# Single waits for the four parts of a product's moving operand, and new positions for a norm's steps between attention's steps

## The edit

`product` takes a third argument, a tally and a key; with it, TensorE waits for part i ahead of the three matmuls of part i, and no longer for part 3 ahead of the first. This is used for the products that read HA in projections, HM in the MLP's first layer, G in its second, and ZH and ZL in the last matrix (not for block 1's values, which wait for all of HA as before).

The four steps of a norm's final part, before at y, y + 0.01, y + 0.02 and y + 0.03, have lists of their own. The first three entries of a list run one step each, and the entry that stands fourth runs all that remains, at whatever position. Sorted by position, "a parts" thus runs one step at 0.01, one at 0.02, and all the rest at 0.03 (the entry at 0.997 finds nothing left); "m parts" runs one step at 0, one at 0.01, and the rest at 0.145; "a parts 0" starts at -0.073 and its last step comes at 0.449; "m parts 0" is as before. The residual's scaling "xb" in block 1's MLP moves from y + 0.4 to y + 0.515. Besides, some positions between units 16 and 112 change, the largest that of the second norm ahead of attention (22.012 to 24.462) and of the third (40.506 to 39.555).

```diff
--- before.py
+++ after.py
@@ -29,14 +29,14 @@
 LAG = 2
 
 PLACE = {
-    "up": [20.361, 37.774, 53.282, 69.2, 84.763, 103.509, 123.675, 150.322],
-    "up end": [35.49, 52.243, 66.359, 84.262, 100.699, 123.295, 147.706, 164.324],
+    "up": [20.358, 37.774, 53.282, 69.2, 84.763, 103.509, 123.675, 150.322],
+    "up end": [35.49, 52.243, 66.405, 84.262, 100.699, 123.295, 147.706, 163.582],
     "m norm": [17.582, 33.706, 50.292, 66.056, 81.912, 97.369, 120.398, 147.186],
-    "m final": [19.93, 35.985, 51.948, 68.347, 84.357, 99.748, 122.714, 149.477],
-    "a norm": [3.377, 20.163, 36.916, 52.263, 68.917, 84.488, 101.558, 116.342, 131.609, 150.183, 165.05],
-    "a final": [7.866, 22.012, 40.506, 55.564, 72.704, 88.512, 104.539, 119.432, 134.701, 153.576, 168.822],
+    "m final": [19.93, 35.985, 52.119, 68.347, 84.357, 99.967, 122.714, 149.477],
+    "a norm": [3.377, 20.163, 36.916, 52.263, 68.634, 84.488, 101.708, 116.342, 131.609, 150.183, 165.05],
+    "a final": [7.866, 24.462, 39.555, 55.564, 72.704, 88.512, 104.539, 119.432, 134.701, 153.576, 168.822],
     "trig": [3.589, 20.401, 35.517],
-    "out": [17.616, 33.486, 49.425, 65.605, 81.749, 97.151, 113.474, 129.833, 145.534, 161.755, 177.973, 191.6,
+    "out": [17.616, 33.486, 49.609, 65.605, 81.749, 97.151, 113.474, 129.833, 145.534, 161.755, 177.973, 191.6,
         194.901],
     "first": [137.43, 169.55, 179.31, 193.854, 198],
     "z norm": [141.577, 174.923, 183.064, 198.2, 202.6],
@@ -61,11 +61,15 @@
     "z stats": [-0.298, 0.784, 0.657, 1.406, 2.27],
     "z parts": [0.874, 2.977, 2.496, 0.743],
     "last step": [0.67, 1.463],
-    "a stats": [0.101, 1.202, 1.481, 1.791, 2.6],
+    "a stats": [0.101, 1.202, 1.42, 1.791, 2.61],
     "m stats": [-0.005, 1.086, 0.904, 1.25, 1.935],
+    "a parts": [0.997, 0.01, 0.02, 0.03],
+    "a parts 0": [0, -0.073, 0.02, 0.449],
+    "m parts": [0, 0.01, 1.323, 0.145],
+    "m parts 0": [0, 0.01, 0.02, 0.03],
     "down": [0.802],
     "start": [-14.853, 6, -2.831, -0.049],
-    "ada": [7.098, 23.049, 25.596, 28.55, 31.58, 34.773, 37.115, 40.064, 43.72, 46.196, 49.144],
+    "ada": [7.098, 23.077, 25.596, 29.324, 31.58, 34.532, 37.115, 40.064, 43.72, 46.196, 49.144],
 }
 
 COLS = {}
@@ -505,7 +509,7 @@
             i = ("a", *ORDER[k + 1])
             x, y = PLACE["a norm"][k], PLACE["a final"][k]
             self.over(self.stats(i), [x + z for z in (PLACE["a stats"] if centred(i) else (0, 0.65, 1.65))])
-            self.over(self.final(i), [y, y + 0.01, y + 0.02, y + 0.03])
+            self.over(self.final(i), [y + z for z in (PLACE["a parts"] if centred(i) else PLACE["a parts 0"])])
             if k + 1 < 4:
                 x = PLACE["trig"][k]
                 self.over(self.trig(k + 1), [x, x + 1.55, x + 2.75, x + 4.75])
@@ -519,9 +523,9 @@
         i = ("m", L, n)
         x, y = PLACE["m norm"][q], PLACE["m final"][q]
         self.over(self.stats(i), [x + z for z in (PLACE["m stats"] if L else (0.05, 0.65, 1.55))])
-        self.over(self.final(i), [y, y + 0.01, y + 0.02, y + 0.03])
+        self.over(self.final(i), [y + z for z in (PLACE["m parts"] if L else PLACE["m parts 0"])])
         if L == 1:
-            self.at(y + 0.4, self.add, "xb", n, 1)
+            self.at(y + PLACE["m parts"][3] + 0.37, self.add, "xb", n, 1)
         x = PLACE["up"][q]
         r = (PLACE["up end"][q] - x) / 4
         for c in range(4):
@@ -936,9 +940,13 @@
             return p_second.of(*second_before[x]) if x in second_before else (None, 0)
 
         def tensor(e):
-            def product(bank, parts):
+            def product(bank, parts, due=None):
+
+
                 last = len(parts) - 1
                 for i, (w, x) in enumerate(parts):
+                    if due is not None:
+                        e.wait_ge(*due[0].of(*due[1:], i))
                     e.matmul(bank, w[0], x[0], start=(i == 0), stop=False)
                     e.matmul(bank, w[0], x[1], start=False, stop=False)
                     m = e.matmul(bank, w[1], x[0], start=False, stop=(i == last))
@@ -1004,17 +1012,17 @@
                     if what == "k" and L == 2:
                         name = ("kv", 2, 0)
                         w, latent = piece(n, *name), piece(n, *LATENT)
-                        parts = [(part(w, 0, 128), latent)]
+                        parts, due = [(part(w, 0, 128), latent)], None
                         e.wait_ge(*d_ck.of(n))
                     else:
                         name = ("k" if what == "kd" else what, L, t)
                         w = piece(n, *name)
                         parts = [(part(w, 128 * c, 128 * c + 128), (HA[:, 0, c, :], HA[:, 1, c, :]))
                                  for c in range(4)]
-                        e.wait_ge(*d_nlo.of(("a", L, n), 3))
+                        due = d_nlo, ("a", L, n)
                     e.wait_ge(*ready(n, *name))
                     e.wait_ge(*dp.over(u))
-                    product(bank[:, :], parts).then_inc(*p_qkv.up(*k))
+                    product(bank[:, :], parts, due).then_inc(*p_qkv.up(*k))
                     uses(p_qkv, k, n, name)
                 elif kind == "ro2":
                     k, f, g, u = a
@@ -1137,14 +1145,13 @@
                 elif kind == "up":
                     q, c, j, us, f = a
                     L, n = divmod(q, 4)
-                    e.wait_ge(*d_nlo.of(("m", L, n), 3))
                     for x, u in enumerate(us):
                         name = (("gate", "up") if L == 0 else ("up",))[x], L, 4 * c + j
                         w = piece(n, *name)
                         e.wait_ge(*ready(n, *name))
                         e.wait_ge(*dp.over(u))
                         product(dp.buf(u)[:, :], [(part(w, 128 * kc, 128 * kc + 128), (HM[:, 0, kc, :], HM[:, 1, kc, :]))
-                                                  for kc in range(4)]).then_inc(*p_up.up(q, c, j, x))
+                                                  for kc in range(4)], (d_nlo, ("m", L, n))).then_inc(*p_up.up(q, c, j, x))
                         uses(p_up, (q, c, j, x), n, name)
                 elif kind == "down":
                     q, c, m, u = a
@@ -1152,11 +1159,10 @@
                     names = [("down", L, 4 * c + j) for j in range(4)]
                     for j in range(4):
                         e.wait_ge(*ready(n, *names[j]))
-                        e.wait_ge(*d_glo.of(q, c, j))
                     e.wait_ge(*dp.over(u))
                     product(dp.buf(u)[:, :], [(part(piece(n, *names[j]), 128 * m, 128 * m + 128),
                                                (G[:, j, 0, :], G[:, j, 1, :]))
-                                              for j in range(4)]).then_inc(*p_down.up(q, c, m))
+                                              for j in range(4)], (d_glo, q, c)).then_inc(*p_down.up(q, c, m))
                     uses(p_down, (q, c, m), n, *names)
                 elif kind == "first":
                     n, t, m, h, us = a
@@ -1188,10 +1194,9 @@
                     sp = span(h)
                     w = piece(n, "w3", 3, m)
                     e.wait_ge(*ready(n, "w3", 3, m))
-                    e.wait_ge(*d_nlo.of(("z", h, n), 3))
                     e.wait_ge(*dp.over(u))
                     product(dp.buf(u)[:, sp], [(part(w, 128 * c, 128 * c + 128), target(("z", h, n), c))
-                                               for c in range(4)]).then_inc(*p_last.up(n, m, h))
+                                               for c in range(4)], (d_nlo, ("z", h, n))).then_inc(*p_last.up(n, m, h))
                     uses(p_last, (n, m, h), n, ("w3", 3, m))
 
         def vector(e):
```

## The computation

```python
x = block0(x)  # adaptive RMS norm, 8-head attention with rope (one K/V head), RMS norm, silu(gate) * up, down
x = block1(x)  # adaptive layer norm, 16-head attention on unit q and k, layer norm, gelu MLP
x = block2(x)  # adaptive layer norm, latent K/V attention with a sparse mask
x = block3(x)  # 8 experts of 64 features (gelu), adaptive layer norm, silu, output matrix, residual

def ada_norm(x, t):                 # centred in blocks 1 and 2, plain mean square in block 0
    n = (x - mean(x)) * rsqrt(var(x) + eps)
    return n * (1 + scale(t)) + shift(t)
```

## Baseline

| | |
|---|---|
| median of 3 runs | 2081.14 us (2078.93 to 2084.55) |
| profiled execution | 2079.02 us, span 2077.1 us |
| TensorE matmuls busy | 1904.8 us (92%) |
| VectorE / ScalarE / GpSimd busy | 1114.6 (54%) / 1027.6 (49%) / 790.3 us (38%) |
| chain that ended last | PE 73%, DVE 12%, POOL 5%, ACT 5%, issue 4%, DMA 2% |
| mean granted TensorE clock | 0.965 of full speed |

### Its profile

How to read it: one execution, slowest core, us unless ns; L and a number is a source line. 1 busy time by engine, 2 the same in 40 slices (tenths; PEclk the granted TensorE clock), 3 DMA queues, 4 the chain that set the end, 5 groups by cost and what they waited for, 6 DMA issues and landing times.

```text
span 2077.1 us, 35268 instructions
## 1 busy us (share of the span) xinstructions
PE 1904.8 (92%) x12880; PEld 1507.4 (73%) x12880; DVE 1114.6 (54%) x3184; ACT 1027.6 (49%) x2473; POOL 790.3 (38%) x1094
## 2 busy tenths in 40 slices
PE   4789999999999999999899999989999989978977
PEld 3567777888778878887778777868876768755565
DVE  5756444644553365345664676574554675456353
ACT  3543323433343354443555465555567466368665
POOL 4555652211114242234667454326332432233220
PEclk9999999999999999999999999989999989989989
DMA  7235767555445445444345434523434425322311
GB/s 265 89 127 193 239 223 266 200 193 188 162 163 178 158 139 178 158 145 165 129 171 185 152 127 138 184 102 113 152 112 142 157 77 187 128 77 69 120 62 51
DMA packets 98795, 314.84 MB, mean 152 GB/s; under 512 B 11584, under 2 KB 13376, under 8 KB 97088
## 3 DMA queue, kind: packets, MB, share of 16 engines
q1 hardware_dynamic: 98624, 312.58, 43.9%
HBM read 242.55 MB, written 66.58 MB: 149 GB/s over the span
## 4 chain that ended last, share of the span: by engine, by line
PE 73%; DVE 12%; POOL 5%; ACT 5%; issue 4%; DMA 2%; SPq 0%; POOLq 0%; DVEq 0%; ACTq 0%
PE B L190 67%; PE B L193 6%; POOL R L208 2%; DVE FB L211 2%; DVE T L208 2%; DMA ST<-in_wpack 2%; DVE SS L214 1%; ACT FB L196 1%; ACT SS L196 1%; POOL W L208 1%; DVE PT L202 1%; POOL SS L205 1%; DVE FB L208 1%; DVE HA L211 1%; DVE Y L208 1%
## 5 line engine op out<-in xcount | busy, mean ns | idle before, releaser
L205 POOL TENSOR_SCALAR SS<-SS,NM 128x256 f32<-128x256 f32 (+1 forms) x640 | 289.0, 469 | 778.1 <-DVE NM L220 777.8
L190 PE MATMUL B<-HM,W 128*128 128x512 f32 x2304 | 538.3, 394 | 14.7 <-DVE HM L211 8.5
L190 PEld LDWEIGHTS B<-HM,W 128*128 128x128 f32 x2304 | 437.1, 190 | 108.6 <-DVE HM L211 9.4
L190 PE MATMUL B<-G,W 128*128 128x512 f32 x1536 | 394.9, 407 | 17.7 <-DVE G L208 6.0
L190 PEld LDWEIGHTS B<-G,W 128*128 128x128 f32 x1536 | 287.6, 193 | 88.4 <-issue 18.3
L196 ACT ACTIVATE SS<-SS,NM 128x256 f32<-128x256 f32 (+1 forms) x512 | 240.5, 471 | 117.1 <-DVE NM L214 116.5
L190 PE MATMUL B<-HA,W 128*128 128x512 f32 x864 | 222.1, 408 | 11.9 <-DVE HA L208 7.7
L193 PE MATMUL B<-ident,SS 128*128 128x128 f32 x1152 | 177.3, 291 | 36.6 <-POOL SS L205 30.7
L190 PEld LDWEIGHTS B<-HA,W 128*128 128x128 f32 x864 | 166.1, 196 | 49.6 <-DVE HA L208 8.1
L208 DVE TENSOR_TENSOR G<-FB,G 128x512 fp32r<-128x512 f32 x128 | 100.8, 788 | 171.9 <-ACT G L196 171.8
L193 PEld LDWEIGHTS B<-ident,SS 128*128 128x128 f32 x1152 | 128.2, 146 | 72.6 <-issue 44.5
(11 more groups left out here) (108 smaller groups left out, 2651.0 us busy)
## 6 DMA issues: line engine op xcount, KB each, us to landing
W<-kept SPq DMA_DIRECT2D x357, 512.0 KB, 4.2
kept<-W SPq DMA_DIRECT2D x119, 512.0 KB, 4.7
ST<-in_wpack SPq DMA_DIRECT2D x139, 256.0 KB, 2.9
Y<-in_adaw SPq DMA_DIRECT2D x12, 1024.0 KB, 5.9
FB<-FB SPq DMA_DIRECT2D x52, 64.0 KB, 3.0
X<-in_xT SPq DMA_DIRECT2D x1, 3072.0 KB, 14.4
out_xT<-X SPq DMA_DIRECT2D x12, 256.0 KB, 2.1
FB<-in_pos SPq DMA_DIRECT2D x4, 256.0 KB, 4.3
```

The lines of the kernel that those rows point to most:

```text
L190: return self.real.matmul(*a, **k) if self.real is not None else self
L205: return self.real.tensor_scalar(*a, **k) if self.real is not None else self
```

## Expected

TensorE, busy 92% of the span (1904.8 us), bounds the kernel. About 10 us at five long stalls plus 5 us at G make 15 us of idle time, two thirds kept, 10 us: 2071 us, range 2061 to 2083.

## On the chip

Run time went down by 1.1%.

The changed kernel takes 2059.59 us (median, 2054.84 to 2062.12) against 2082.85 us before, measured beside it: 23.3 us less, a ratio of 0.9889 with a 95% interval of 0.9868 to 0.9911. The forecast was 2071 us with a range of 2061 to 2083.

A forecast was written before the change was run, and what follows sets the result against it.

The forecast's parts named there:

- Faster, by filling TensorE's waits: On TensorE, busy 1904.8 us with no matrix product added or removed, only idle time can change; faster 0.62.
- New positions for the norms: In the schedule, moved positions mostly change little; moving some norms between neighbouring steps is worth plus or minus 4 us.
- the late entries of the lists find nothing left to run: In both centred lists, late entries have nothing left to run, so a norm's low parts still go out nearly together.
- A long wait for a norm's low parts: At five long stalls (two HM, two HA, one ZL), three parts done early move 2.2 us into each; about 10 us.
- The pace of the low parts: VectorE writes the last two low parts in 0.73 us each, the same pace as TensorE's 0.75 us a part.
- the product behind the long ZL wait: At the ZL stall the product is half as wide, so 1.1 us moves into the wait, not 2.2.
- The waits on G: Ahead of products reading G, eight waits of 0.75 us on average can nearly all be filled: about 5 us.
- A third comes back as waits on softmax: A step later, waits on softmax tiles that follow VectorE and GpSimd return part; two thirds of 15 us kept, 10 us.
- The way to the other side: A moved norm final or output makes the next product or softmax wait, some 8 us at two places: 2087 us; slower 0.08.

## Afterwards

### Why the prediction was right in its direction and wrong in its size

The main cause is the single waits: ahead of each three matmuls of a product TensorE waits for the one part of the operand that they read (of a norm's output in HA, HM or ZH and ZL, or of the MLP's activation in G), and no longer for the low halves of all four parts ahead of the first. With them alone, and every position as before, the kernel took 2059.97 us against 2082.87; with the whole change it took 2059.59. With the new positions alone, and each product still waiting for all four low parts, it took 2085.36 us.

**Faster, by filling TensorE's waits: right.** TensorE's busy time stayed (1904.8 us, then 1904.1), and its idle time fell from 172.3 to 148.6 us.

**New positions for the norms: nothing on balance, plus or minus 4 us: right.** Alone they cost 2.5 us (ratio 1.0011, 1.0000 to 1.0022), and beside the single waits they changed nothing that can be measured. The reading that the late entries of the lists find nothing left to run fits the runs: single waits with the lists took 2065.34 us, no better than without them.

**A long wait for a norm's low parts gives back 2.2 us, five of them 10 us: too small.** This is the term that was mis-sized: with single waits for the norms' outputs alone, and the wait on G as before, the kernel took 2065.73 us, 17.1 us below before. The forecast took a quarter of a product from one that ran at full clock (3.01 us for twelve matmuls, 0.75 us a part). But the products in question stand behind a stall, and there the granted clock is lower: in the 5 us from the first HM product on (the first to read a norm's output ahead of an MLP) it was 0.70, with 16 matmuls done, and behind the stall ahead of block 1's first HM product 0.57, with 13. In the stretches at the low clock matmuls start 0.427 us apart, later 0.227 us. That is the lower of the clock's two levels, 1.2 GHz, and then 2.4 GHz, after the engine had stood idle for 3.3 and 7.9 us. With transposes of the identity, which do no work of the kernel, put into the first of these stalls the clock was 1.00 over 5 us, 22 matmuls were done, and the product ended 3.07 us after the last low part in place of 4.44. The Trainium skill, page "TensorE: Matmul & The Clock Gate", Part 1 on the clock gate, says that "the default state is throttled, and activity releases the throttle", and gives 426.7 ns between matmuls of 512 columns at the low level; this trace agrees, with 0.427 us.

So three parts of a product that are moved into a stall take with them three parts at the low clock. The time from the landing of the last low part to the end of the first product that reads it, from the starts and durations in the traces of before and of the single waits alone:

| product | before, us | single waits, us | less, us |
|---|---|---|---|
| first HA product | 4.92 | 1.96 | 2.96 |
| block 0's first HM product | 4.44 | 1.01 | 3.43 |
| block 1's first HM product | 5.06 | 1.75 | 3.31 |
| HA product of the last item | 4.42 | 2.83 | 1.59 |
| block 1's last tile, first HM product | 3.07 | 2.32 | 0.75 |
| first ZH product | 4.46 | 2.73 | 1.73 |
| ten products that read G, together | 33.97 | 24.09 | 9.88 |

The six rows of the norms come to 13.8 us, where the forecast had 10; what makes 17.1 us of them in the time stays open. The pace of the low parts was mis-sized too, without harm: VectorE writes only the last two back to back, and at the five long stalls the first lands 3.6 to 5.4 us ahead of the last, since the multiplication of the next part lies between. So there was time for most of the slow parts as well.

The forecast also took the product behind the long ZL wait for half as wide, at 1.1 us. In the trace its twelve matmuls are 128x512 like the others; it gained 1.7 us. That this product and the HA product of the last item gained least of the five has another reason: both write the PSUM bank that holds the factor of the norm ahead of them, which VectorE reads in four multiplications (FB<-Y,B), so they cannot begin before the fourth. From the timeline with the single waits alone:

```profile
1832.54 4.59 PE L190 MATMUL B<-HA,W 128*128 128x512 f32 x12 [2.35 <-DVE FB L211]
...
1977.36 0.68 DVE L208 TENSOR_TENSOR FB<-Y,B 128x512 f32<-128x512 f32 x1
...
1978.14 0.77 PE L190 MATMUL B<-ZH,W 128*128 128x512 f32 x1 [4.58 <-DVE FB L208]
```

The HA product began 2.46 us and the ZH product 2.34 us after its first low part had landed, and each 0.10 us after that multiplication. What held them then was the bank and not the low parts.

**The waits on G give 5 us: right in the time, by another count.** The single waits on G alone took 5.3 us off the time (2076.50 us against 2081.80, ratio 0.9975, 0.9960 to 0.9990). In the traces the ten products end 9.9 us earlier behind their last low part, so the forecast, which had counted the recorded idle time alone, left out about as much as was lost again elsewhere; with the single waits on G alone, for instance, an HA product that had run at once waited 2.11 us for the transfer of its weights. A product that finds its first part ready also follows the matmul before it without a pause, where a product behind a wait on G began 0.25 us after its last low part had landed, and the one long stall of 2.37 us cost 1.6 us more in its product, at the low clock (4.57 us for twelve matmuls, with the single waits 2.99).

**A third comes back as waits on softmax: not as forecast.** By the table 13.8 + 9.9 = 23.7 us were to be had; 22.9 us came by the medians and 17.5 us by the two traced spans, which are single executions (that of before was near the fastest of its kernel, that of the single waits the slowest of four). How much is given back stays open between the two. Where the traces show a loss, it is not at softmax: the waits on softmax tiles that GpSimd writes went from 30.7 to 28.2 us. Three larger losses in the trace of the single waits alone are these. Behind the longest stall on G, the next HA product, which had run at once, waited 1.99 us for the transfer of its weights. A product that reads G, which behind a stall of 3.15 us had taken 3.02 us, took 5.49 us behind one of 3.37 us. And at block 1's first HM product only 1.4 of the 3.31 us arrived as lead over the kernel before: VectorE wrote the low parts more slowly there (the last came 1.2 us later than the lead up to then would have had it), and the product behind it still ran at the low clock.

Together: the forecast had 10 us at the norms and 5 at G, and kept two thirds. Alone, the norm waits took 17.1 us and the waits on G 5.3, and both together 22.9 us: the error is the price of the norm waits first, and the third taken off second.

**The way to the other side, a moved norm that makes the next product wait some 8 us at two places: seen, but smaller.** The new positions did make new stalls: with the old waits, the product behind the norm that moved from 22.012 to 24.462 stood still for 2.71 us and ran 5.49 us for twelve matmuls; in the changed kernel it stood still for 2.99 us. With the old waits and the new positions the waits for low parts rose from 36.8 to 51.0 us, but all of TensorE's idle time only from 172.3 to 176.5 us.

### What to carry to other kernels

Where a product waits for an operand that another engine writes part by part, wait for each part ahead of the matmuls that read it: here four waits in place of one took 1.1% off a kernel whose TensorE was 92% busy, without a change to the order of the work. Price such a wait not by the recorded idle time alone, but by the time from the last part's landing to the product's end, and take that from a product behind a stall, since it can run at the lower clock. Look at what the product waits for next: at two of the five long stalls it was a PSUM bank that the norm still held. When a change mixes a wait and a schedule, run each alone before crediting either.

### What the runs showed of the hardware

Even some shorter stalls of TensorE, of 2.37 us on G and 3.29 us on HM, had a product behind them that ran partly at the low clock: 4.57 and 4.39 us for twelve matmuls in place of 3.01. The length of a short stall does not settle it: the same stall of 1.51 us ahead of one product on G stands in all eight traced executions, and the product took 3.03 to 3.04 us in three of them and 4.32 to 5.49 in five. So up to 2.5 us at one product can differ between two single executions for that reason alone. Behind the ten stalls of 6.9 us and more ahead of such a product in these traces, its twelve matmuls always took 4.36 to 5.49 us.

Keeping the engine busy with idle transposes held the clock (1.00 over the 5 us that had been at 0.70) where they filled the stall up to 1.64 us of its end; where they stopped 3.56 us too early, the clock over the next 5 us was 0.70 and the product still took 4.4 us.
